# A three-layer graph network on one core: the last layer's own products and the load of x, moved from the end of the kernel into the bodies of the last layer's gathers

## What was changed

- SP: `load_own2(i)` stands inside the bodies of layer 2, behind the two unit loads of body i, for i = 0 to 48. It waits for the own products of the chunk before, then loads the chunk's own input (256 KB) into a single buffer and the chunk's x (128 KB; three DMAs for the last chunk) into `x_nat`. The load of x ahead of the units and the own loads after the sums are gone.
- TensorE: `own_2(i)` at the end of body i waits for these loads and for VectorE's addition of the chunk before, then makes the four own matmuls into PSUM bank 7. In the last stage `result` is two transposes.
- VectorE: `add_own2(i - 1)` at the start of body i adds bank 7 to x in `x_nat`. `add_result` at the end is as before.
- `own2` moves to ring buffers 18 and 19, which the gathers of layer 2 don't use; `sum_stage` to 0 to 7.
- The maximum of the degrees is taken once ahead of the branch for irregular edges and once within it, instead of behind it; the semaphores `s_part` and `s_late_begin`, which nobody waits for, become `s_begin`.

```diff
-        own2 = ring[:, 0:DEPTH, :].rearrange("p (u k) c -> p u k c", u=DEPTH // 2)
-        sum_stage = ring[:, DEPTH:2 * DEPTH, :]
+        own2 = ring[:, max(PER_BODY) - 2:max(PER_BODY), :]
+        assert PER_BODY[2] <= max(PER_BODY) - 2 and BODIES[2] > CHUNKS
+        sum_stage = ring[:, 0:DEPTH, :]
...
+            def load_own2(n):
+                if not (isinstance(n, int) and n == 0):
+                    sp.wait_ge(s_own2mm, n)
+                sp.dma_start(own2.rearrange("p k c -> p (k c)"), input_dram[2][ds(n, 1)].rearrange("a p c -> p (a c)")).then_inc(s_last_own, 16)
+                if last_chunk(n):
+                    sp.dma_start(x_nat[:, BLOCKS - 2, :], x[(BLOCKS - 2) * P:body_rows, :]).then_inc(s_last_own, 16)
+                    sp.dma_start(x_nat[0:LAST_ROWS, BLOCKS - 1, :], x[body_rows:NODES, :]).then_inc(s_last_own, 16)
+                else:
+                    sp.dma_start(x_nat[:, ds(n * 2, 2), :], x[ds(n * CH, CH), :].rearrange("(b p) f -> p b f", p=P)).then_inc(s_last_own, 16)
...
                         sp.dma_start(unit_rows[b][layer], rows[:, ds(unit * 2, 2), :]).then_inc(s_unit[b], 16)
+                    if layer == 2 and not (isinstance(i, int) and i >= CHUNKS):
+                        load_own2(i)
...
             stores(2, s_h2, s_pev)
-            for part in range(OUT_PARTS):
-                first, end = (b * BLOCKS // OUT_PARTS for b in (part, part + 1))
-                full = min(end, BLOCKS - 1)
-                sp.dma_start(x_nat[:, first:full, :], x[first * P:full * P, :].rearrange("(b p) f -> p b f", p=P)).then_inc(s_x_again, 16)
-            sp.dma_start(x_nat[0:LAST_ROWS, BLOCKS - 1, :], x[body_rows:NODES, :]).then_inc(s_x_again, 16)
             load_units(2)
 
             sp.wait_ge(s_summed, 3)
-
-            def load_own2(n, u, t):
-                wait(sp, s_finT, n - (DEPTH // 2 - 1))
-                sp.dma_start(own2[:, u % (DEPTH // 2)].rearrange("p k c -> p (k c)"),
-                             input_dram[2][ds(n, 1)].rearrange("a p c -> p (a c)")).then_inc(s_own[u % (DEPTH // 2)], 16)
-            each_chunk(sp, load_own2)
...
+            def own_2(n):
+                pe.wait_ge(s_last_own, CHUNKS * 32 + 16 if last_chunk(n) else n * 32 + 32)
+                if not (isinstance(n, int) and n == 0):
+                    pe.wait_ge(s_own2_acc, n)
+                for j in range(2):
+                    for k in range(2):
+                        last = nc.tensor.matmul(ps[:, 7, j * P:(j + 1) * P], own2[:, k, j * P:(j + 1) * P], w2[:, k, OUT_C:2 * OUT_C],
+                                                start=(k == 0), stop=(k == 1))
+                last.then_inc(s_own2mm, 1)
...
                             if s == 1:
                                 done.then_inc(s_unit_used, 1)
+                    if layer == 2 and not (isinstance(i, int) and i >= CHUNKS):
+                        own_2(i)
...
             def result(n, u, t):
-                pe.wait_ge(s_own[u % (DEPTH // 2)], (t * 2 + (u // (DEPTH // 2) + 1 + uses(CHUNKS, u % (DEPTH // 2), DEPTH))) * 16)
                 wait(pe, s_res, n - (DEPTH - 1))
                 pe.wait_ge(s_fin, n + 1)
                 for j in range(2):
-                    to = ps[:, u, j * P:(j + 1) * P]
-                    for k in range(2):
-                        nc.tensor.matmul(to, own2[:, u % (DEPTH // 2), k, j * P:(j + 1) * P], w2[:, k, OUT_C:2 * OUT_C],
-                                         start=(k == 0), stop=False)
-                    last = nc.tensor.matmul(to, sum_stage[:, u, j * P:(j + 1) * P], ident[:, :], start=False, stop=True)
+                    last = nc.tensor.transpose(ps[:, u, j * P:(j + 1) * P], sum_stage[:, u, j * P:(j + 1) * P], ident[:, :])
                 last.then_inc(s_finT, 1)
...
+            def add_own2(n):
+                dve.wait_ge(s_own2mm, n + 1)
+                here = big[:, 1, ds(n * CH, CH)]
+                V.tensor_tensor(here, here, ps[:, 7, 0:CH], ALU.add).then_inc(s_own2_acc, 1)
+
...
-                dense_bodies(dve, layer, lambda i, units, last: add_parts(layer, i, last=last))
+                def body(i, units, last):
+                    if layer == 2 and not (isinstance(i, int) and (i == 0 or i > CHUNKS)):
+                        add_own2(i - 1)
+                    add_parts(layer, i, last=last)
+                dense_bodies(dve, layer, body)
...
-            dve.wait_ge(s_x_again, 16 * (OUT_PARTS + 1))
+            dve.wait_ge(s_own2_acc, CHUNKS)
```

More of the change, by code:

```diff
@@ L289, in gnn_kernel @@
         s_idx = [sem(f"s_idx{layer}") for layer in range(3)]
-        s_part = [sem(f"s_part{layer}") for layer in range(3)]
         s_rows = [sem(f"s_rows{g}") for g in range(PARTS)]
@@ L304, in gnn_kernel @@
         s_late_idx = sem("s_late_idx")
-        s_late_begin = sem("s_late_begin")
         s_late_rows = [sem(f"s_late_rows{k}") for k in range(2)]
@@ L332, in gnn_kernel @@
         s_pev = sem("s_pev")
-        s_x_again = sem("s_x_again")
+        s_last_own = sem("s_last_own")
+        s_own2mm = sem("s_own2mm")
+        s_own2_acc = sem("s_own2_acc")
         s_last_scaled = sem("s_last_scaled")
@@ L696, in gather @@
                         pool.wait_ge(s_idx[layer], i * PARTS + (g + 1))
-                        pool.sem_inc(s_part[layer], 1)
+                        pool.sem_inc(s_begin, 1)
                         for j in range(n):
@@ L707, in gather_late @@
                     pool.wait_ge(s_late_idx, t + 1)
-                    pool.sem_inc(s_late_begin, 1)
+                    pool.sem_inc(s_begin, 1)
                     pool.indirect_dma_start(
@@ L1437, in _ @@
             dve.wait_ge(s_acc[0], BODIES[0] * PER_BODY[0])
+            link(V.tensor_scalar(degrees[0:BLOCKS, :], degree_ps, 1.0, None, ALU.max))
             dve.sem_inc(s_degree, 1)
@@ L1457, in _ @@
                     dve.wait_ge(s_tallied, t + 1)
+                link(V.tensor_scalar(degrees[0:BLOCKS, :], degree_ps, 1.0, None, ALU.max), s_sort)
                 link(V.tensor_tensor_scan(base, ones[:, 0:BUCKETS], counts, 0.0, ALU.mult, ALU.add), s_sort)
@@ L1507, in _ @@
                 sum_late(0)
-            link(V.tensor_scalar(degrees[0:BLOCKS, :], degree_ps, 1.0, None, ALU.max))
             V.reciprocal(degrees[0:BLOCKS, :], degrees[0:BLOCKS, :]).then_inc(s_inv, 1)
```

## What the kernel has to compute

```python
def _sage_conv(x, src, dst, Wl, bl, Wr):
    agg = segment_sum(x[src], dst, num_segments=N)
    deg = segment_sum(ones, dst, num_segments=N)
    mean = agg / maximum(deg, 1.0)[:, None]
    return mean @ Wl + bl + x @ Wr            # x @ Wr: the "own product" of a node

h = relu(layernorm(x))
h = relu(batchnorm(_sage_conv(h, src, dst, Wl0, bl0, Wr0), g0, b0))   # 128 -> 256
h = relu(batchnorm(_sage_conv(h, src, dst, Wl1, bl1, Wr1), g1, b1))   # 256 -> 256
return x + _sage_conv(h, src, dst, Wl2, bl2, Wr2)                     # 256 -> 128
```

## Where the time went without the edit

| | us |
|---|---|
| median of three runs | 4706.61 |
| the profiled execution, its time | 4704.45 |
| the profiled execution, its span (first to last instruction) | 4702.6 |
| busy TensorE / VectorE / ScalarE / GpSimd | 3601.8 / 1966.6 / 666.1 / 3178.1 |
| layer 2's gathers, first issue to the end of the last | 3569.85 to 4604.82 |
| the last stage, first scaling to the end of the span | 4611.72 to 4702.6 |

### Profiler output for the unedited kernel

One profiled execution on the slowest core, in us unless ns is written; L12 is line 12 of the kernel. 1 busy time (PEld: TensorE's weight loads), 2 busy tenths in 40 slices (PEclk: granted clock), 3 DMA queues, 4 the chain that ended last, 5 costly groups with the idle time before them and its releaser, 6 DMA issues.

```text
span 4702.6 us, 62658 instructions
## 1 busy us (share of the span) xinstructions
PE 3601.8 (77%) x16020; PEld 2336.4 (50%) x16020; DVE 1966.6 (42%) x5344; ACT 666.1 (14%) x1712; POOL 3178.1 (68%) x3027
## 2 busy tenths in 40 slices
PE   3346666666658887598999999999896888888876
PEld 1234333333434444586666666666584444444446
DVE  4546777778755555652222222222171222222212
ACT  3001234444420000141000000000012000000002
POOL 2778888778875555315777777777644777777774
PEclk6567888888778888698999899999898888888887
DMA  6212444555679876237676676676659887888886
GB/s 171 60 51 69 145 171 180 193 197 224 229 241 231 207 207 174 97 130 233 202 207 204 200 211 200 203 208 201 207 156 281 217 221 208 217 218 223 209 221 197
DMA packets 928868, 896.10 MB, mean 191 GB/s; under 512 B 62823, under 2 KB 832505, under 8 KB 921754
## 3 DMA queue, kind: packets, MB, share of 16 engines
q1 hardware_dynamic: 819210, 643.90, 46.2%
q0 software_dynamic: 106432, 250.27, 18.4%
q10 hardware_dynamic: 3152, 1.06, 0.1%
HBM read 683.01 MB, written 211.98 MB: 190 GB/s over the span
## 4 chain that ended last, share of the span: by engine, by line
PE 42%; issue 17%; POOL 13%; DVE 13%; DMA 10%; DVEq 3%; SPq 1%; ACT 1%; POOLq 0%; ACTq 0%
PE ps L1082 15%; POOL ring L699 13%; PE ps L930 12%; DMA ring<-table,idx_now 7%; DVE area L1398 5%; PE ps L964 4%; DVE big L1267 2%; PE ps L944 2%; PE ps L1124 2%; PE ps L1109 2%; DVEq L1270 2%; DVE area L1295 1%; DVE wrong L1292 1%; PE ps L952 1%; DMA table<-area 1%
## 5 line engine op out<-in xcount | busy, mean ns | idle before, releaser
L699 POOL DMA_INDIRECT ring<-table,idx_now x2836 | 3024.1, 1066 | 1174.7 <-issue 912.3
L1267 DVE TENSOR_TENSOR big<-big,ps 128x32 f32 (+1 forms) x2836 | 567.4, 200 | 2350.8 <-PE ps L930 1958.8
L1082 PE MATMUL ps<-area 128*128 128x512 f32 (+1 forms) x2744 | 1386.6, 652 | 23.9 <-DMA area<-table 23.0
L930 PEld LDWEIGHTS ps<-onehot,ring 128*128 128x128 f32 x7632 | 1035.3, 211 | 733.6 <-issue 708.4
L930 PE MATMUL ps<-onehot,ring 128*128 128x32 f32 x7632 | 1023.6, 289 | 484.3 <-DMA ring<-table,idx_now 243.9
L1082 PEld LDWEIGHTS ps<-area 128*128 128x128 f32 x2744 | 556.2, 215 | 565.4 <-issue 542.1
L944 PE MATMUL ps<-area 128*128 128x392 f16 x2208 | 519.4, 395 | 218.0 <-DVE area L1398 216.5
L1398 DVE TENSOR_TENSOR area<-iota_code,area 128x3136 f16<-128x3136 f16 (+4 forms) x568 | 649.3, 1205 | 46.4 <-PE ps L944 43.0
L803 ACT ACTIVATE idx_now<-idx_all 128x5 int32 (+3 forms) x608 | 125.0, 207 | 3179.9 <-PE ps L930 3168.5
L944 PEld LDWEIGHTS ps<-area 128*128 128x128 f16 x2208 | 237.0, 115 | 468.3 <-DVE area L1398 261.2
L816 ACT ACTIVATE big<-ps 128x392 f32<-128x392 f32 x736 | 351.6, 498 | 407.8 <-PE ps L944 405.8
(11 more groups left out here) (138 smaller groups left out, 1503.8 us busy)
## 6 DMA issues: line engine op xcount, KB each, us to landing
edge_count<-big SPq DMA_DIRECT2D x46, 3136.0 KB
area<-edge_count SPq DMA_DIRECT2D x98, 1472.0 KB
area<-edge_count SPq DMA_DIRECT2D x98, 960.0 KB
big<-edge_count SPq DMA_DIRECT2D x37, 1536.0 KB, 7.8
ring<-table,idx_now POOLq DMA_INDIRECT x2836
area<-table SPq DMA_DIRECT2D x98, 256.0 KB
ring<-input SPq DMA_DIRECT2D x98, 256.0 KB, 2.7
input<-ring SPq DMA_DIRECT2D x48, 512.0 KB, 3.9
```

The source lines that it names most:

```text
L699: pool.indirect_dma_start(out=ring[:, g * n + j, 0:width], out_offset=None, in_=table[layer][:, :], in_offset=bass.IndirectOffsetOnAxis(ap ...
L930: last = nc.tensor.matmul(to[:, m * W:(m + 1) * W], ring[:, k, m * P:(m + 1) * P], onehot[:, k, :], start=True, stop=True)
L1082: last = nc.tensor.matmul(dense_ps(layer, f, k)[:, 0:(end - h) * HB].rearrange("p (h c) -> p h c", c=HB), unit_rows[b][layer][:, s, f * P: ...
L1267: V.tensor_tensor(sums, sums, step, ALU.add).then_inc(s_acc[layer], 1)
```

## A guess before measuring

The prediction took POOL's gather issue rate to bound layer 2's bodies and TensorE's chain, then stores, the last stage. Gains of 15.3 and 48.8 us made -64.1: 4704.45 to 4640.3, plus 2.2 for the median, 4642 us, range 4634 to 4663.

## Measured

New time over old: 0.9872, so faster.

The changed kernel takes 4650.03 us (median of 4 runs, 4641.65 to 4652.68) beside 4706.27 (also 4 runs) for the kernel before; the ratio is 0.9872, interval 0.9857 to 0.9887. A second set gave 4646.06 (4640.2 to 4646.93) beside 4705.43, ratio 0.9862, interval 0.9846 to 0.9878. Forecast were 4642, between 4634 and 4663: faster, as forecast, and by 56 to 59 us where 64 were forecast.

A forecast was written before the change was run, and what follows sets the result against it.

The forecast's parts named there:

- The bound: Layer 2's bodies run at POOL's gather issue rate: 1.25 us a gather, 19.97 us a body.
- x ahead of the units, -15.3: Start of layer 2: without x's loads ahead of the first unit's, POOL's 15.57 us stall goes, gaining 15.3 us.
- Own products in the bodies, 0: Layer 2's bodies: 0.9 us more TensorE work at full clock stays under POOL's 20, cost 0.
- Loads in the bodies, 0: Layer 2's bodies: 0.39 MB more a body raises the DMA share from 0.83 to 0.91, cost 0.
- A: Rival: layer 2's bodies turn to the DMA's or TensorE's pace, 10 to 25 us, 4652 to 4667; chance 0.08.
- D: Rival: unit loads become the bound through SP's queue in layer 2's bodies, 132 us slower, 4774; chance 0.04.
- The slack behind it: Layer 2's bodies: at least 6.5 us between ACT's staged indices and POOL beginning that part, from the third body on.
- The last stage, 42.1: First scaling to the end takes 42.1 us against 90.9, at POOL's and ACT's pace, gaining 48.8 us.
- The 1 us for slow stretches: Last stage: 1 us added for low-clock stretches, where TensorE's transposes at 0.75 us a chunk exceed POOL's 0.686.
- The term: End of last stage: 5.7 us behind the last addition, from 3.1 of storing, 2.2 of completion and 0.4 of issue.
- rival C: Last stage at the low clock throughout, 0.75 us a chunk, TensorE above POOL: +2 us, 4644; chance 0.07.
- the median stands 2.2 above: Whole kernel: the median was taken as 2.2 us above the 4640.3 forecast against the profiled execution, giving 4642.

## Review

### Why the prediction was right, point by point

*The bound.* Right. POOL's issue rate set the bodies before and after. It held while TensorE's own products were made six times over and with 312 GB/s on the DMA engines, and gave way only when TensorE had 20.6 us of work at full clock.

*x ahead of the units, -15.3.* Measured 14.5 from first to last gather (1035.0 before, 1020.5 after), and 14.1 and 15.2 by undoing it and by doing it alone. When the first gathered rows had been summed the first unit was there: its dense matmuls began at 3592.72 without a wait.

*Own products in the bodies, 0.* Right, for a reason better than the one given: I named 3.8 us of idle time a body at the clock of the moment. At full clock TensorE had 6.5 us.

*Loads in the bodies, 0.* Right. Share 0.90 where 0.91 was estimated; SP's two issues 0.39 us each, at the low end of the two prices given, so the 2 us taken for both were too much. Rivals A and D needed a price that isn't there. The 25 us kept for A in the range were not needed. The slack behind it was read a little too high: from ACT's staged indices to POOL's part the least was 6.1 us before (4594.04 to 4600.13), not 6.5, and it is 4.9 in the changed kernel (4456.65 to 4461.53).

*The last stage, 42.1.* Measured 42.8, and the gain 48.1 for the 48.8 forecast. Two of its terms were off, each by little, and in opposite directions. The 1 us for slow stretches wasn't spent: the last addition ended at +35.5, where POOL's pace alone gives +35.4. It came from a wrong reading of the earlier trace rows: 0.75 a chunk was not what two transposes take at the low clock but ACT's pace in that stage, where ACT was busy 12.75 us of the 14 from 100 to 114. In the changed kernel the two transposes of a chunk start 0.27 us apart at the low clock, and the next chunk's weights wait for ACT (busy us, mean ns, then idle us and who ended it):

```profile
L1166 PEld LDWEIGHTS ps<-ident,ring 128*128 128x128 f32 x98 | 14.1, 203 | 23.7 <-ACT ring L897 18.8 <-issue 4.6 <-DVE big L1618 0.4
```

And behind the last addition came 7.3 us, not 5.7. The term followed SP alone, for which it was even too high: SP was through 4.9 us behind the last addition. What it left out is that the end also waits for GpSimd, whose drain ended 8.9 us behind its last scaling.

*The clock in the last stage (rival C).* The clock came as that rival has it, its price did not: the granted clock was 0.50 in all of the last stage, where before it was 1.00 from 4618 on. It cost nothing: at the low clock the stage still went at POOL's pace. Why the clock stayed low is not shown. The Trainium skill (TensorE: Matmul & The Clock Gate, HAM oscillation), on which the rival drew, blames waits between bursts. The trace has such waits, short ones: 18.8 us in all, about 0.4 a chunk, though TensorE is busy 33.1 us of 35 by its records, whose ends are modelled. The Trainium skill says on the same page, under PE-mode transpose, that transposes don't count as work for the clock in the same way. The trace fits that too: the first stage's transposes ran at 0.50 as well, and the kernel before made the same sums' transposes as plain matmuls, among own products and hardly without a pause (20.0 of 20 us busy from 4620 on, clock 1.00). The change took away the plain matmuls and the density together, and no run separates the two.

*The sum and the median.* The local sum was -64.1 and came to -62.6. The step that was off by most stands outside of it: with "the median stands 2.2 above" the forecast took the stages ahead of layer 2 as equal in both kernels to 2 us. In the first set the medians differ by 56.2 where the local times differ by 62.6, so 6.4 us went to those stages, in the second 59.4. The profile that the forecast went by, with layer 2 at 3569.85, was one of the early starts, and the starts lie over 20 us. That is also the size of what the kernel's runs differ by, 16.8 us in 21 runs, and more than the 9.4 that I gave as the least one can tell; the medians and their intervals of 0.15% still held the result apart.

### What to carry to other kernels

Look for the stage that is bound by something which the moved work doesn't use: here GpSimd's issue of gathers, beside which TensorE had a third of its time at full clock and the DMA engines a quarter of their bytes to spare. Ask of each moved DMA what stood behind it in its queue: 27 to 32 of the 63 us gained, by the way one splits them, came from the unit loads and the stores no longer standing behind x and the own inputs, and stores put among loads that the last stage waits for gained nothing that the times show. At the end of a program look at every engine's last record, not only at the last store: here 2.3 us belong to GpSimd. When an early stage wanders by more than a term of your sum, read both traces from a common point behind it.

### What the runs showed of the hardware that I had not expected

- **Spare time on TensorE is more than its idle time.** More work raised the granted clock (0.90, 0.93, 0.98, 1.00 with the own products once, three, six and eight times), so an estimated 4.5 us more work a body made it only 2.5 us busier (16.8 to 19.3 of 20).
- **A stage of transposes ran at 1.2 GHz for 35 us though TensorE was busy 33.1 of them by its records.** The kernel before, with plain matmuls of which a third transposed by the identity, began its last stage's matmuls at 4613.77 and was at 2.4 GHz from 4618 on. Whether it is the transposes or the short waits between them that kept the clock down is open.
- **A DMA share of 1.01 or 1.13 in the profile is not the end.** 274 and 312 GB/s were moved in the bodies and layer 2's gathers took 1020.8 and 1022.9 us from first to last, where the changed kernel's two profiles have 1020.5 and 1019.2.
- **The end of the span waits for GpSimd's drain.** In all fourteen traces GpSimd's drain at the program's end is 17.1 us long and ends 8.9 us behind the end of its last scaling. Where scaling ends late that is the end of the span: 7.3 us behind the last addition in the changed kernel, in its repetition and with the shorter last store, while the last bytes moved 3.2 and 4.6 us before it. Where other work follows the scaling it costs nothing: the kernel before ended 0.2 us behind SP's drain, with its last bytes moving within its last microsecond. What GpSimd does in those 8.9 us the traces don't say.
